# A three-layer graph network on one core: one tile in 15 of the row gathers replaced by columns that ScalarE and VectorE copy

**Profile.** One profiled execution on the slowest core, in us unless ns is written; L12 is line 12 of the kernel. 1 busy time (PEld: TensorE's weight loads), 2 busy tenths in 40 slices (PEclk: granted clock), 3 DMA queues, 4 the chain that ended last, 5 costly groups with the idle time before them and its releaser, 6 DMA issues.

```text
span 12679.8 us, 138413 instructions
## 1 busy us (share of the span) xinstructions
PE 7050.6 (56%) x26735; PEld 5559.1 (44%) x26735; DVE 5478.1 (43%) x13727; ACT 1286.7 (10%) x4110; POOL 9474.2 (75%) x9984
## 2 busy tenths in 40 slices
PE   5545455454545533333333333347777777777777
PEld 4444444444444533333333333335555555555555
DVE  6555555555555333333333333343333333333332
ACT  1000000000000000000000000011111111111111
POOL 5777777777777677777777777767777777777777
PEclk5555555555555555555555555555555555555555
DMA  3333333333333333333333333333333333333333
GB/s 116 92 92 92 92 92 92 92 92 92 91 92 92 107 92 92 92 92 92 92 92 92 92 92 92 92 106 87 86 87 86 86 87 86 87 87 86 86 87 93
DMA packets 980877, 1162.54 MB, mean 92 GB/s; under 512 B 504974, under 2 KB 752752, under 8 KB 980602
## 3 DMA queue, kind: packets, MB, share of 16 engines
q0 software_dynamic: 319200, 490.93, 20.0%
q1 hardware_dynamic: 661546, 671.36, 15.8%
q10 hardware_dynamic: 112, 0.04, 0.0%
HBM read 651.86 MB, written 509.46 MB: 92 GB/s over the span
## 4 chain that ended last, share of the span: by engine, by line
POOL 43%; issue 35%; DMA 11%; DVE 10%; POOLq 1%; PE 0%; SPq 0%; DVEq 0%; ACT 0%; ACTq 0%
POOL rows_ring L441 41%; DMA rows_ring<-table,src_ring 10%; DVE state_ring L971 7%; DVE rows_ring L956 3%; POOL agg L476 2%; POOLq L263 0%; PE bank L531 0%; PE bank L506 0%; SPq L345 0%; DVEq L955 0%; DMA agg<-running,row_ring 0%; DMA fix_vals<-running,fix_row 0%; POOLq L439 0%; DMA running<-fix_vals,fix_row 0%; DVE act_t L850 0%
## 5 line engine op out<-in xcount | busy, mean ns | idle before, releaser
L441 POOL DMA_INDIRECT rows_ring<-table,src_ring x9675 | 9172.6, 948 | 3066.5 <-issue 2785.6
L586 PE MATMUL bank<-w_edge_sb,attr_ring 32*128 32x96 f32 x12900 | 3150.5, 427 | 2459.1 <-DMA attr_ring<-in_ea 2458.1
L956 DVE TENSOR_TENSOR rows_ring<-bank,rows_ring 128x480 f32<-128x480 f32 x1935 | 1272.8, 658 | 6392.4 <-DMA rows_ring<-table,src_ring 6392.4
L586 PEld LDWEIGHTS bank<-w_edge_sb,attr_ring 32*128 32x128 f32 x12900 | 2842.9, 324 | 2701.9 <-issue 2611.1
L971 DVE SCALAR_TENSOR_TENSOR state_ring<-state_ring,keep_ring,rows_ring 128x96 f32<-128x96 f32 x9675 | 3114.3, 322 | 445.3 <-DVE rows_ring L956 126.6
L604 PE MATMUL bank<-attr_ring,w_h_sb 18*96 18x512 f32 x1290 | 1297.4, 1107 | 928.8 <-DMA attr_ring<-in_ea 926.6
L594 PE MATMUL bank<-lo_hot,hi_hot 128*98 128x128 bf16 x3225 | 496.2, 318 | 2019.9 <-DVE hi_hot L950 2019.9
L617 PE MATMUL bank<-w_e_sb,hid_ring 97*128 97x96 f32 x6450 | 1579.1, 432 | 0.0
L617 PEld LDWEIGHTS bank<-w_e_sb,hid_ring 97*128 97x128 f32 x6450 | 1423.6, 328 | 178.8 <-issue 178.8
L594 PEld LDWEIGHTS bank<-lo_hot,hi_hot 128*98 128x98 bf16 x3225 | 360.1, 194 | 2175.5 <-DVE hi_hot L950 2175.5
L749 ACT ACTIVATE keep_ring<-keep_mul,far_below 128x5 f32 (+1 forms) x1290 | 385.5, 299 | 7624.8 <-DVE state_ring L971 7618.2
(11 more groups left out here) (100 smaller groups left out, 986.7 us busy)
## 6 DMA issues: line engine op xcount, KB each, us to landing
running<-state_ring SPq DMA_DIRECT2D x1935, 240.0 KB, 2.0
rows_ring<-table,src_ring POOLq DMA_INDIRECT x9675, 2.5
attr_ring<-in_ea SPq DMA_DIRECT2D x1290, 80.0 KB, 2.2
src_ring<-in_src SPq DMA_DIRECT2D x1935, 2.5 KB, 1.7
attr_ring<-in_ea SPq DMA_DIRECT2D x645, 45.0 KB
feat_dram<-feat_t SPq DMA_DIRECT2D x42, 336.0 KB, 3.4
prev_t<-feat_dram SPq DMA_DIRECT2D x42, 336.0 KB, 3.6
table<-store SPq DMA_DIRECT2D x28, 336.0 KB, 2.8
```

The costliest lines, as they stand in the source:

```text
L441: pool.indirect_dma_start(rows_ring[:, r, c, :], None, table[k][:, :], bass.IndirectOffsetOnAxis(ap=src_ring[:, r, c:c + 1], axis=0),).the ...
L586: last = nc.tensor.matmul(term[r][:, c * D:c * D + D], attr_ring[0:DE0, r, c * P:c * P + P], w[:, :], start=True, stop=True)
L956: v.tensor_tensor(flat(rows_ring[:, r]), term[r][:, 0:BD], flat(rows_ring[:, r]), join).then_inc(combined[k], 1)
```

**Timings so far.**

| what | before |
|---|---|
| median of 3 runs (lowest to highest) | 12,686.82 us (12,684.26 to 12,689.29) |
| the profiled execution: own time / span | 12,681.61 us / 12,679.8 us |
| busy: PE, PE weight loads, VectorE | 7,050.6, 5,559.1, 5,478.1 us |
| busy: ScalarE, GpSimd | 1,286.7, 9,474.2 us |
| granted TensorE clock, of full speed | 0.502 |
| DMA, mean over the span | 92 GB/s |

**Computes.**

```python
h = relu(layernorm(x))
for W_msg, W_edge, W_root, b in two_layers:              # layers 0 and 1
    msg = h[src] @ W_msg + edge_attr_32 @ W_edge         # one row per edge
    h = leaky_relu(segment_max(msg, dst) + h @ W_root + b)
x = x + h
h = relu(layernorm(x))                                   # layer 2
w = relu(edge_attr_17 @ W1.T + b1) @ W2.T + b2
agg = segment_sum(w * h[src], dst)
x = x + relu(h @ Ws.T + bs + agg @ Wn.T + bn)
```

**Modification.** One tile of each round, the last of batch 2, is no longer gathered by GpSimd. The node features now stay in SBUF, transposed, as `feat_all` (96 features + 2 rows of ones, 12,544 nodes), in place of a copy in DRAM that the node stages stored and loaded again. For the tile, the 128 node numbers are brought as one row (`idx_row`) by small DMAs, loaded into registers of ScalarE or VectorE in groups of at most 32, and each register addresses a copy of one column, 96 x 1, from `feat_all` into `col_rows`, which has two sides for alternate rounds. ScalarE copies 100, 96 and 92 lanes in layers 0, 1 and 2, in three parts a round; VectorE copies the other 28, 32 and 36 at one place of each round, for the round after. TensorE multiplies the columns by `W_msg` onto the edge term in PSUM (layers 0 and 1), or transposes them (layer 2, where VectorE copies the result to the tile's place). Scalars that ScalarE used to copy per batch (`keep_ring`, `digit_ring`) are read in place. The edge loops of ScalarE, VectorE and TensorE run two rounds per pass, with 3 rounds ahead of the loop and 2 behind it; TensorE's node loops are unrolled.

```diff
+MAX_REGS = 32
+ACT_COLS = [[(0, 36), (36, 68), (68, 100)], [(0, 32), (32, 64), (64, 96)], [(0, 32), (32, 64), (64, 92)]]
+DVE_COLS = [(100, 128), (96, 128), (92, 128)]
+HEAD, TAIL = 3, 2
+PAIRS = (ITERS - HEAD - TAIL) // 2
+COL_R, COL_C = RING - 1, SB - 1
+POOL_TILES = [SB - (r == COL_R) for r in range(RING)]
...
-        feat_dram = [dram(f"feat_dram{k}", [D, NPAD]) for k in range(3)]
...
-        feat_t = sb("feat_t", [D, NRING, NB * P])
-        prev_t = sb("prev_t", [D + 2, NRING, NB * P])
+        feat_all = sb("feat_all", [D + 2, NPAD])
...
+        idx_row = sb("idx_row", [1, P], I32)
+        col_rows = sb("col_rows", [D, 2, P])
...
+        def sided_loop(eng, body):
+
+            for i in range(HEAD):
+                body(i, i % 2, i == 0, i < 2, False)
+            with eng.Fori(0, PAIRS) as j:
+                body(j * 2 + HEAD, 1, False, False, False)
+                body(j * 2 + (HEAD + 1), 0, False, False, False)
+            for i in range(ITERS - TAIL, ITERS):
+                body(i, i % 2, False, False, i == ITERS - 1)
...
+        def copy_columns(kind, copy, side, begin, end):
+
+            for first in range(begin, end, MAX_REGS):
+                stop = min(first + MAX_REGS, end)
+                _, cols = nc.values_load_multi_w_load_instructions(
+                    idx_row[0:1, first:stop], engines=[kind], min_val=0, max_val=N - 1,
+                    skip_runtime_bounds_check_because="src holds node numbers")
+                for lane, col in zip(range(first, stop), cols):
+                    last = copy(col_rows[:, side, lane:lane + 1], feat_all[0:D, bass.ds(col, 1)])
+            return last
...
+            def load_idx(i, begin, end, loaded):
+                lanes = src[begin:end, bass.ds(i * (RING * SB) + (COL_R * SB + COL_C), 1)]
+                with nc.allow_non_contiguous_dma("one index of each lane"):
+                    sp.dma_start(idx_row[0:1, begin:end], lanes.rearrange("p o -> o p")).then_inc(loaded, 16)
...
             def edge_phase(k):  # SyncE
...
                         if more:
 
-                            sp.wait_ge(gathered[k][r], (i + 1) * 16 * SB)
+                            sp.wait_ge(gathered[k][r], (i + 1) * 16 * POOL_TILES[r])
+                            sp.sem_inc(idx_turn, 1)
                             load_src(k, (i + 1) * RING + r, r)
+
+                            sp.wait_ge(act_copied[k], i * RING + r + 1)
+                            sp.sem_inc(idx_turn, 1)
+                            load_idx(i + 1, *ACT_COLS[k][r], act_idx_loaded[r])
...
+                        if ahead and r == RING - 1:
+
+                            sp.wait_ge(dve_copied[k], i + 2)
+                            sp.sem_inc(idx_turn, 1)
+                            load_idx(i + 2, *DVE_COLS[k], dve_idx_loaded)
...
-                        for c in range(SB):  # GpSimd
+                        for c in range(POOL_TILES[r]):
                             pool.indirect_dma_start(
...
                             last = nc.tensor.matmul(term[r][:, c * D:c * D + D],
                                                     attr_ring[0:DE0, r, c * P:c * P + P], w[:, :],
-                                                    start=True, stop=True)
+                                                    start=True, stop=not joined)
+                        if r == COL_R:
+
+                            pe.wait_ge(act_copied[k], (i + 1) * RING)
+                            pe.wait_ge(dve_copied[k], i + 1)
+                            last = nc.tensor.matmul(term[r][:, COL_C * D:COL_C * D + D], col_rows[:, side, :],
+                                                    MSG_W[k][:, :], start=False, stop=True)
                         last.then_inc(term_ready[k], 1)
...
-                        if not first:  # ScalarE
-
-                            act.wait_ge(scanned[k], b - RING + 1)
-
-                        source = keep_mul[:, bass.ds(b * SB, SB)]
...
-                        copy.then_inc(keep_copied[k], 1)
...
+                        act.wait_ge(act_idx_loaded[r], (k * ITERS + i + 1) * 16)
+                        if not early:
+
+                            act.wait_ge(term_ready[k], (i - 2) * RING + COL_R + 1)
+                        act.sem_inc(act_turn, 1)
+                        copy_columns(mybir.EngineType.Activation, nc.scalar.copy, side, *ACT_COLS[k][r]
+                                     ).then_inc(act_copied[k], 1)
...
+                def copy_lanes(i, side, early):  # VectorE
+
+                    dve.wait_ge(dve_idx_loaded, (k * ITERS + i + 1) * 16)
+                    if not early:
+
+                        dve.wait_ge(term_ready[k], (i - 2) * RING + COL_R + 1)
+                    dve.sem_inc(dve_turn, 1)
+                    copy_columns(mybir.EngineType.DVE, v.tensor_copy, side, *DVE_COLS[k]
+                                 ).then_inc(dve_copied[k], 1)
...
                             v.scalar_tensor_tensor(out=state_ring[:, r, c, :], in0=before_this,
-                                                   scalar=keep_ring[:, r, c:c + 1], in1=rows_ring[:, r, c, :],
+                                                   scalar=keep[:, bass.ds(b * SB + c, 1)], in1=row,
                                                    op0=op0, op1=op1
                                                    ).then_inc(state_step[k] if c < SB - 1 else scanned[k], 1)
...
+                        if first and r == 0:
+                            copy_lanes(0, 0, True)
+                        if r == first and not last_one:
+                            copy_lanes(i + 1, 1 - side, first)
```

More of the change, by code:

```diff
@@ L65 @@
 FAR = float(1 << 20)
-assert NT % (NB * NRING) == 0 and NITERS > 3 and ITERS > 3
+assert NT % (NB * NRING) == 0 and NITERS > 3 and ITERS == HEAD + 2 * PAIRS + TAIL and HEAD % 2 == 1
 def gnn_program(nc, x, src, dst, ea32, ea17, w1_msg, w1_root, w1_edge, w2_msg, w2_root, w2_edge,
@@ L167, in gnn_program @@
         tail_ps, shift_ps, whole_ps, before_ps = bank[3], bank[4], bank[5], bank[6]
+        turned_ps = bank[5]
         tr_ps = bank[0:2]
@@ L202, in gnn_program @@
         LAYERS = range(3)
-        src_loaded = [[sem(f"src_loaded_{k}_{r}") for r in range(RING)] for k in LAYERS]
-        attr_loaded = [[sem(f"attr_loaded_{k}_{r}") for r in range(RING)] for k in LAYERS]
+        src_loaded = [sem(f"src_loaded_{r}") for r in range(RING)]
+        attr_loaded = [sem(f"attr_loaded_{r}") for r in range(RING)]
         gathered = [[sem(f"gathered_{k}_{r}") for r in range(RING)] for k in LAYERS]
-        dumped = [[sem(f"dumped_{k}_{r}") for r in range(RING)] for k in LAYERS]
+        dumped = [sem(f"dumped_{r}") for r in range(RING)]
         gather_turn = sem("gather_turn")
-        keep_copied = [sem(f"keep_copied_{k}") for k in LAYERS]
         term_ready = [sem(f"term_ready_{k}") for k in LAYERS]
@@ L212, in gnn_program @@
         scanned = [sem(f"batch_scanned_{k}") for k in LAYERS]
+        act_idx_loaded = [sem(f"scalar_indices_loaded_{r}") for r in range(RING)]
+        dve_idx_loaded = sem("vector_indices_loaded")
+        cols_kept = sem("turned_columns_kept")
+        act_turn, dve_turn, idx_turn = sem("scalar_turn"), sem("vector_turn"), sem("index_turn")
+        act_copied = [sem(f"columns_copied_by_scalar_{k}") for k in LAYERS]
+        dve_copied = [sem(f"columns_copied_by_vector_{k}") for k in LAYERS]
         state_init = [sem(f"state_init_{k}") for k in LAYERS]
@@ L243, in gnn_program @@
         root_kept = sem("root_terms_kept")
-        feat_stored = {k: [sem(f"features_stored_{k}_{q}") for q in range(NRING)] for k in (0, 1, 2)}
-        prev_loaded = {k: [sem(f"features_loaded_{k}_{q}") for q in range(NRING)] for k in (1, 2, 3)}
+        s_feat_ones = sem("feature_ones_rows_ready")
         store_ready = [sem(f"store_rows_ready_{k}") for k in PHASES]
@@ L269, in node_loop, with skewed_steps @@
                 body(i, False)
+        def skewed_steps(iters, ring, lead, follow, start=None):
+            steps = iters * ring
+            lead(0, 0, True)
+            for b in range(steps):
+                i, r = divmod(b, ring)
+                if start:
+                    start(i, r, i == 0)
+                if b + 1 < steps:
+                    lead((b + 1) // ring, (b + 1) % ring, b + 1 < ring)
+                follow(i, r, i == 0)
         def skewed_loop(eng, iters, ring, lead, follow, ahead=1, start=None):
@@ L292, in skewed_loop, with node_tile @@
                 body(i, False, iters - i)
-        def node_batch_t(i, q):
-            return bass.ds((i * NRING + q) * (NB * P), NB * P)
+        feat_cols = feat_all[:, :].rearrange("d (p t) -> d t p", t=NT)
+        def node_tile(rows, i, q, c, n=1):
+            return feat_cols[0:rows, bass.ds((i * NRING + q) * NB + c, n), :]
+        def copy_columns(kind, copy, side, begin, end):
[7 more added lines that the diff above has]
+            return last
         def node_cols(i, q):
@@ L356, in node_phase @@
```

(103 more changed lines are left out.)

56 lines of the change are left out of this document (24 added, 32 removed).

**Estimate beforehand.** GpSimd's row gathers were taken to bound all three edge stages: 12,687 us less 808 us for 645 gathers gives 11,879 us, and some 20 us for filling the column pipeline makes 11,900 us, range 11,840 to 12,750 us.

**Outcome.** Run time went down by 4.9%.

The changed kernel takes 12,067.72 us (12,066.19 to 12,068.93, 4 runs) against 12,685.54 us before: ratio 0.9513, 95% interval 0.9496 to 0.9529. It is 618 us faster, where the sum of the prediction had 808 us from the gathers. The profiled execution took 12,068.7 us, its span is 12,066.7 us.

What follows compares the result with a forecast made beforehand.

Steps and rivals of the forecast that it cites:

- the sum of the prediction: Whole kernel: 12,687 - 808 = 11,879 us, if the 128 lanes are copied within the shorter round of 17.54 us.
- the gathers alone: GpSimd, all three edge stages: one gather fewer a round, 645 x 1.253 = 808 us off the path setting the end.
- The features' trip through DRAM: Node stages: taking it out frees a queue that nothing there ends on; counted at nothing.
- the step that failed: VectorE, first layer: busy 10.8 us of a 17.54 us round, leaving 6.7 us for 28 lanes, 240 ns each.
- the lane was well sized: ScalarE edge rounds: a copy may start every 0.1 us; an index load may cost about 60 ns before ScalarE bounds.
- The rival: ScalarE: serial load, address, copy at 200 ns a lane, 20.0, 19.2, 21.5 us a round, 13,617 us; slower by over 0.2%: 0.22.

**Why the prediction was right in its range and 168 us too low.**

**The gain.** The prediction took it from the gathers alone, 645 at 1.253 us, 808 us, because GpSimd ran them without waiting. With the gathers put back and everything else of the change kept, the kernel took 12,712.65 us, and the kernel before, beside it on the same chip, 12,712.78 us. So the fall from 12,685.5 to 12,067.7 us is due to the 645 gathers that GpSimd no longer makes. In layers 1 and 2 the round came out at 17.54 and 17.55 us, where 17.54 us had been computed. The features' trip through DRAM, which the prediction counted at nothing, was worth nothing that this run shows. That the time lay inside the range says less: 11,840 to 12,750 us takes in the full gain and no gain alike.

**Where the rest went.** In layer 0 the round took 18.36 us, 0.82 us too long, 176 us over 215 rounds. Two engines needed more than 17.54 us there. VectorE held the round in the changed kernel, where the matmul on the copied columns hardly waited for ScalarE (1.2 us in 3,500 us); ScalarE was close behind and held it once VectorE was lightened. Leaving out 14 columns on VectorE gained nothing (ratio 0.9513, the change's own), 14 on ScalarE nothing (0.9519), 14 on both brought the round to 17.53 us and the ratio to 0.9388. The prediction made its sum depend on each engine copying its lanes in 17.54 us, and the sum took that as met.

**VectorE: the step that failed is its free time.** The prediction took 10.8 us of busy time from a round and gave the remaining 6.7 us to 28 lanes. The lanes fitted: 5.63 us, 201 ns each. What didn't fit was the other work, 18.36 - 5.63 = 12.7 us and not 10.8 us. Busy time leaves out gaps between an engine's own steps, and the change made these wider: each scan step now reads its scalar at an address from a register, and steps start 0.46 us apart in place of 0.35 us, by estimate 15 x 0.11 = 1.65 us a round. The diff showed that edit, and the prediction didn't price it. With the five scalars of a batch first copied to a fixed place (0.17 us a batch), the steps returned to about 0.36 us apart and the ratio fell to 0.9434.

**ScalarE: the lane was well sized, a term was missing.** The prediction had 0.1 us a copy and some 60 ns a lane for the index as the most that ScalarE could bear. Measured are 0.096 us and 62 ns, 158 ns a lane in a group of 32. But at the start of each loop pass, once in two rounds, the gap was 5.42 us where other groups had 2.08 us: 3.3 us a pass, 1.7 us a round. A pass of two rounds took 36.46 us in one timeline; without those 3.3 us a round would be 16.6 us, which fits 17.54 us, and with them it is 18.2 us, which doesn't. The instruction queue moved 0.09 MB in the kernel before and 14.12 MB after. With the scalars at a fixed place and four rounds in each pass, half as many long gaps, the layer-0 round was 17.52 us and the ratio 0.9369: 11,887 us with all lanes copied, 8 us from the computed 11,879 us. The Trainium skill, page "Runtime: NRT & Kernel Launch", section "Instruction fetch mechanics", says that a taken branch to code outside the current window of instructions stalls until that code is fetched. Gap and bytes here agree with that, though no run timed a fetch by itself, so the fetch as the cause of the gap is argued and not shown.

**The rival.** It had load and copy run one after the other at 200 ns a lane, so that ScalarE would need about 20 us a round and the kernel 13,617 us. The order was right, the price was not: on ScalarE a lane cost 158 ns. The section "Instruction fetch mechanics" of the Trainium skill, page "Runtime: NRT & Kernel Launch", states some 200 ns for each register loaded. Here, from a row in SBUF, 32 took 2.0 us on ScalarE, 62 ns each, and the measurement decides.

**What to carry to other kernels.**

When work moves from a bound engine to idle ones, add up each helper's whole round, with the gaps between its own instructions, and do it in the stage where it is fullest: VectorE was 75% busy (2,614 of 3,500 us) and waited for no other engine. Where an edit replaces a fixed operand by one at a register's address in a chain of short dependent steps, price it per step (0.11 us here). If two engines are full at about the same round, lightening either alone can show nothing (14 lanes off one engine left the ratio at 0.95); lightening both (0.9388) tells that from a cause elsewhere.

**What the runs showed of the hardware that was not expected.**

- A jump back to the start of a long loop body cost ScalarE about 3.3 us in layer 0: 5.42 us before the first group of a pass, against 2.08 us before the others. With 14 lanes taken off VectorE the same gap was 6.1 us, with the scalars at a fixed place 5.07 us. Why it differs between these kernels wasn't tried.
- The granted TensorE clock was 0.50 of full speed (1.2 GHz) throughout the edge stages in the profiled execution before and 1.00 (2.4 GHz) in the one after. The same edge matmul is recorded at 427 ns in both, and the kernel with all gathers put back took the same time at 1.00 as the kernel before at 0.50. One and the same kernel was granted different clocks too: of seven executions of the kernel before on another chip five were granted 0.50, one 0.67 and one 1.00, and all took 12,686.3 to 12,690.4 us. These times show no gain from the higher clock.
